# One logarithm and one exponential for the roots of three subtiles

## The diff under test

The statistics of Z, x1 and F of a subtile lie in one tile `rst` instead of three, and one batch b takes the roots of Z of subtile b, of x1 of subtile b-1 and of F of subtile b-2 in one logarithm and one exponential of two or three columns. At the end batches with fewer columns follow. The places of the steps in each engine's order are worked out from the batches.

```diff
+BATCH = [(b, b - 1 if b >= 1 else None, b - 2 if b >= 2 else None) for b in range(11)]
+BATCH += [(11, 10, None), (None, 11, 9), (None, None, 10), (None, None, 11)]
...
-                z_free = x + 1.2 + 5.6
-                dve.append((x + 1.2, "zstat", u[1]))
-                act.append((x + 1.2 + 4.0, "zroot", u[1]))
-                dve.append((x + 1.2 + 5.5, "x1", u[1]))
-                act.append((x + 1.2 + 10.0, "x1root", u[1]))
-                dve.append((x + 1.2 + 11.5, "ln3", u[1]))
-                sp.append((x + 1.2 + 12.5, "turn", u[1]))
...
-                f_free = x + 1.2 + 6.1
-                dve.append((x + 1.2, "fstat", u[1]))
-                act.append((x + 1.2 + 4.0, "froot", u[1]))
-                dve.append((x + 1.2 + 6.0, "final", u[1]))
...
+    for b, (z, x, f) in enumerate(BATCH):
...
+            at = max(end["O", z, 1], z_free)
+            dve.append((at + 1.0, "zstat", z))
...
+            dve.append((max(end["F", f, 1], f_free) + 1.0, "fstat", f))
+            at = max(at, end["F", f, 1], f_free)
+        act.append((at + 3.4, "roots", b))
+        if x is not None:
+            dve.append((at + 4.2, "ln3", x))
+            sp.append((at + 5.1, "turn", x))
+        if z is not None:
+            dve.append((at + 5.1, "x1", z))
+            z_free = at + 6.5
+        if f is not None:
+            dve.append((at + 8.3, "final", f))
+            f_free = at + 9.6
+            sp.append((at + 10.8, "store", f))
+            sp.append((at + 14.0, "resid", f + 4))
...
         def layer3(s):
-            xt = xst[:, s % 2, :]
-            V.wait_ge(s_xroot, s + 1)
+            xt = rst[:, 3 * ((s + 1) % 2) + 1, :]
+            V.wait_ge(s_root, s + 2)
...
+        def roots(b):
+
+            z, x, f = BATCH[b]
+            cols = []
+            if z is not None:
+                A.wait_ge(s_zstat, z + 1)
+                cols.append(3 * (z % 2))
+            if x is not None:
+                A.wait_ge(s_xstat, x + 1)
+                cols.append(3 * ((x + 1) % 2) + 1)
+            if f is not None:
+                A.wait_ge(s_fstat, f + 1)
+                cols.append(3 * (f % 2) + 2)
+            step = cols[1] - cols[0] if len(cols) > 1 else 1
+            st = rst[:, cols[0]:cols[-1] + 1:step, :]
+            A.activation(out=st[:, :, 14:15], in_=st[:, :, 13:14], func=AF.Ln, bias=cst[:, 0:1],
+                         scale=1.0).then_inc(s_rootlog, 1)
+            A.wait_ge(s_rootlog, b + 1)
+            A.activation(out=st[:, :, 15:16], in_=st[:, :, 14:15], func=AF.Exp, scale=-0.5).then_inc(s_root, 1)
```

More of the change, by code:

```diff
@@ L240, in make_order @@
             dve.append((x + 1.4, "negc", u[1]))
[L241 to L244, removed]
-                z_free = x + 1.2 + 5.6
-                dve.append((x + 1.2, "zstat", u[1]))
-                act.append((x + 1.2 + 4.0, "zroot", u[1]))
-                dve.append((x + 1.2 + 5.5, "x1", u[1]))
-                act.append((x + 1.2 + 10.0, "x1root", u[1]))
-                dve.append((x + 1.2 + 11.5, "ln3", u[1]))
-                sp.append((x + 1.2 + 12.5, "turn", u[1]))
[L252 to L255, removed]
-                f_free = x + 1.2 + 6.1
-                dve.append((x + 1.2, "fstat", u[1]))
-                act.append((x + 1.2 + 4.0, "froot", u[1]))
-                dve.append((x + 1.2 + 6.0, "final", u[1]))
-                sp.append((x + 1.2 + 9.0, "store", u[1]))
-                if u[1] + 4 < 16:
-                    sp.append((x + 1.2 + 12.0, "resid", u[1] + 4))
+    for b, (z, x, f) in enumerate(BATCH):
+        at = 0.0
+        if z is not None:
+            for eh in range(2):
+                dve.append((max(end["O", z, eh], z_free) + 0.2 + 0.1 * eh, "zadd", (z, eh)))
+            at = max(end["O", z, 1], z_free)
+            dve.append((at + 1.0, "zstat", z))
+        if f is not None:
+            for eh in range(2):
+                dve.append((max(end["F", f, eh], f_free) + 0.2 + 0.1 * eh, "fadd", (f, eh)))
+            dve.append((max(end["F", f, 1], f_free) + 1.0, "fstat", f))
[12 more added lines that the diff above has]
+            sp.append((at + 14.0, "resid", f + 4))
     for s in range(4):
@@ L446, in build_nc @@
     lnst = sb("lnst", [128, 2, 16], F32)
-    zst = sb("zst", [128, 2, 16], F32)
-    xst = sb("xst", [128, 2, 16], F32)
-    fst = sb("fst", [128, 2, 16], F32)
+    rst = sb("rst", [128, 6, 16], F32)
     sml = sb("sml", [128, 4, 2], F32)
@@ L557, in build_nc @@
     s_zstat = sem("s_zstat")
-    s_zlog = sem("s_zlog")
-    s_zroot = sem("s_zroot")
+    s_rootlog = sem("s_rootlog")
+    s_root = sem("s_root")
     s_x1 = sem("s_x1")
@@ L562, in build_nc @@
     s_xstat = sem("s_xstat")
-    s_xlog = sem("s_xlog")
-    s_xroot = sem("s_xroot")
     s_ln3 = sem("s_ln3")
@@ L569, in build_nc @@
     s_fstat = sem("s_fstat")
-    s_flog = sem("s_flog")
-    s_froot = sem("s_froot")
     s_fin = sem("s_fin")
@@ L969, in zstat @@
         def zstat(s):
-            st = zst[:, s % 2, :]
+            st = rst[:, 3 * (s % 2), :]
             for eh in range(2):
@@ L977, in x1 @@
         def x1(s):
-            st, xt = zst[:, s % 2, :], xst[:, s % 2, :]
-            V.wait_ge(s_zroot, s + 1)
+            st, xt = rst[:, 3 * (s % 2), :], rst[:, 3 * ((s + 1) % 2) + 1, :]
+            V.wait_ge(s_root, s + 1)
             V.wait_ge(s_res[s % 4], 16 * (s // 4 + 1))
@@ L984, in x1 @@
             V.wait_ge(s_x1, 2 * s + 1)
+            if s >= 2:
+                V.wait_ge(s_ln3, s - 1)
             for eh in range(2):
@@ L1009, in fstat @@
         def fstat(s):
-            st = fst[:, s % 2, :]
+            st = rst[:, 3 * (s % 2) + 2, :]
             for eh in range(2):
@@ L1017, in final @@
         def final(s):
-            st, x = fst[:, s % 2, :], xr[s % 4]
-            V.wait_ge(s_froot, s + 1)
+            st, x = rst[:, 3 * (s % 2) + 2, :], xr[s % 4]
+            V.wait_ge(s_root, s + 3 if s < 9 else s + 4)
             V.scalar_tensor_tensor(out=x[:], in0=ff[:], scalar=st[:, 15:16], in1=x[:],
@@ L1259, in scalar_engine @@
                 exp(key)
[L1260 to L1265, removed]
+            elif kind == "roots":
+                roots(key)
             elif kind == "zrow":
```

## The program it belongs to

```
a   = attn(layernorm(x))           # 16 heads of 64, causal, every 4th key left out; then @ Wp + bp
x1  = x + layernorm(a)             # a is called Z in the kernel
f   = layernorm(x1) @ W[idx] + b[idx]   # idx: argmax of logits plus Gumbel noise
out = x1 + layernorm(f)            # f is called F
# layernorm: (x - mean) / sqrt(var + 1e-5), x is (4, 4096, 1024), no weights
```

## Where the time went without the edit

| | |
|---|---|
| measured time, median of 3 | 772.43 us |
| profiled execution, its time | 773.7 us |
| its span on the slowest core | 772.6 us |
| TensorE (PE) busy | 671.6 us, 87% |
| ScalarE (ACT) busy | 529.3 us, 69% |
| VectorE (DVE) busy | 422.4 us, 55% |
| 640 to 680 us: PE, ACT, DVE busy | 38.64, 35.44, 32.58 of 40 us |
| 740 us to the end: PE, ACT, DVE busy | 17.43, 18.67, 23.95 us |

### One profiled run, no edit

The page is one execution under the profiler, slowest core; times in us unless marked ns, Lnnn a source line. Parts: engine busy times, 40 slices in busy tenths (PEclk is TensorE's granted clock), DMA queues, the critical chain, the costliest instruction groups (busy, mean ns, idle before and its releaser), DMA issues.

```text
span 772.6 us, 17090 instructions; the slowest of 8 cores (751.8 to 772.6 us)
## 1 busy us (share of the span) xinstructions
PE 671.6 (87%) x5716; PEld 254.3 (33%) x5716; DVE 422.4 (55%) x758; ACT 529.3 (69%) x710; POOL 135.9 (18%) x230
## 2 busy tenths in 40 slices
PE   2598879998999999899999849898999999999855
PEld 1354324343333343233323313222333333332322
DVE  3347556766564635533433213267766766986496
ACT  3243347454797787988787538888888888888246
POOL 1010012222211221112121411110110110750100
PEclk9999989999999999999999969999999999999988
DMA  9998469852754080317000250611223223142314
GB/s 169 174 198 181 103 147 161 193 135 46 133 118 97 17 152 15 58 29 109 25 8 16 47 92 1 179 28 44 69 88 94 80 85 98 34 132 84 118 33 136
DMA packets 78179, 72.00 MB, mean 93 GB/s; under 512 B 58512, under 2 KB 58768, under 8 KB 78096
## 3 DMA queue, kind: packets, MB, share of 16 engines
q1 hardware_dynamic: 72060, 59.50, 31.0%
q0 software_dynamic: 5664, 11.14, 9.9%
q10 hardware_dynamic: 372, 0.27, 0.1%
HBM read 60.68 MB, written 8.52 MB: 90 GB/s over the span
## 4 chain that ended last, share of the span: by engine, by line
PE 60%; issue 12%; ACT 12%; DVE 7%; DMA 6%; another core or an unknown queue 2%; ACTq 1%; POOL 0%; DVEq 0%; SPq 0%; POOLq 0%
PE sps L708 11%; PE yz L745 10%; ACT Pr L1189 9%; PE pj L649 9%; PE pj L665 8%; PE pj L658 6%; PE pj L693 4%; PE yz L763 4%; PE pj L684 4%; DMA wkb<-wk 3%; DMA zr<-zev 1%; PE yz L649 1%; PE yz L665 1%; PE yz L658 1%
## 5 line engine op out<-in xcount | busy, mean ns | idle before, releaser
L1189 ACT ACTIVATE Pr<-sps,negc 128x1024 bf16<-128x1024 f32 (+1 forms) x416 | 429.5, 1079 | 117.6 <-PE sps L710 97.7
L1301 POOL TENSOR_TENSOR Pr<-Pr,mk_sb 128x172 bf16<-128x172 bf16 x192 | 100.2, 541 | 506.6 <-ACT Pr L1189 506.4
L708 PE MATMUL sps<-QY,Ksb 64*128 64x512 bf16 (+2 forms) x480 | 137.4, 347 | 30.2 <-ACT Pr L1189 22.5
L710 PE MATMUL sps<-QY,Ksb 64*128 64x512 bf16 (+2 forms) x480 | 139.0, 350 | 0.0
L745 PE MATMUL yz<-Pr,Vsb 128*32 128x512 bf16 (+5 forms) x1920 | 127.3, 351 | 6.4 <-DVE yev L941 3.2
L763 PE MATMUL yz<-Pr,cbf 128*32 128x512 bf16 (+2 forms) x960 | 81.8, 346 | 0.0
L708 PEld LDWEIGHTS sps<-QY,Ksb 64*128 64x128 bf16 x480 | 35.7, 93 | 137.1 <-issue 134.3
L863 DVE TENSOR_TENSOR Vsb<-pj,bvb 128x512 bf16<-128x512 f32 x41 | 28.2, 688 | 75.2 <-PE pj L665 54.3
L658 PE MATMUL pj<-fmQ,wqb 128*128 128x512 bf16 x224 | 56.7, 397 | 6.4 <-DMA fmQ<-tok 4.5
L745 PEld LDWEIGHTS yz<-Pr,Vsb 128*32 128x32 bf16 x1920 | 31.5, 95 | 88.1 <-issue 86.4
L649 PE MATMUL pj<-fmA,wkb 128*128 128x384 bf16 x224 | 45.1, 343 | 9.8 <-DMA wkb<-wk 4.5
(11 more groups left out here) (182 smaller groups left out, 753.8 us busy)
## 6 DMA issues: line engine op xcount, KB each, us to landing
xin<-xkv SPq DMA_DIRECT2D x21, 512.0 KB, 4.4
xr<-xq SPq DMA_DIRECT2D x16, 512.0 KB, 3.3
zb<-zscr SPq DMA_DIRECT2D x62, 128.0 KB, 3.4
xin<-xq SPq DMA_DIRECT2D x12, 512.0 KB, 4.3
out<-xr SPq DMA_DIRECT2D x12, 512.0 KB, 2.7
wkb<-wk POOLq DMA_DIRECT2D x2, 1024.0 KB, 18.3
wvb<-wv POOLq DMA_DIRECT2D x2, 1024.0 KB, 16.5
wqb<-wq POOLq DMA_DIRECT2D x2, 1024.0 KB, 14.7
```

The source lines that it names most:

```text
L708: PE.matmul(sps[s % 2][:, 0, off:off + w], Ksb[0:64, g, hp, kc:kc + 128], QY[0:64, t, hp, n0:n0 + w], start=True, stop=True, tile_position ...
L710: mm = PE.matmul(sps[s % 2][:, 1, off:off + w], Ksb[64:128, g, hp, kc:kc + 128], QY[64:128, t, hp, n0:n0 + w], start=True, stop=True, tile ...
L1189: A.activation(out=Pr[:, s % 4, :, 0:wide], in_=sps[s % 2][:, :, 0:wide], func=AF.Exp, bias=negc[:, k:k + 1], scale=0.125).then_inc(s_exp, 1)
L1301: op = G.tensor_tensor(out=view, in0=view, in1=mk[:, j:j + 1, :].broadcast_to([128, 2, BAND]), op=ALU.mult)
```

## Forecast, written ahead of the run

TensorE, the fuller engine in the last tile's attention, could regain at most its 12.1 us of waits for exponentials. The count was 772.4 - 4 + 1 = 769.4 us; predicted 769.5 us, range 762 to 777.

## On the chip

Change in run time: +0.42%.

With the change the kernel took 774.32 us (median of 11 runs), before 771.18 us (median of 11 runs of the same comparison): a ratio of 1.0042, 95% interval 1.0025 to 1.0059. The ratio leaves out 5 of the 22 executions, in which the cores of one die ran slower at a lower clock. The kernel became slower by some 3 us, where 3 us less had been forecast.

The account below looks back on a forecast made before the run.

Parts of the forecast that it names:

- What ScalarE saves: Last query tile's attention: 21 fewer pairs of logarithm and exponential, 0.53 us each, bring TensorE 4 us less waiting.
- What the new order costs: Last query tile's attention: a batch and the exponentials behind it wait for its last statistics; 1 us taken back.
- The transpose "mostly hides": First-layer subtile: 1.7 us from root to the transpose's issue, against some 10 us of other TensorE products, mostly hides.
- The strongest way to lose: Z buffer frees later; TensorE stalls about 1.2 us in ten rounds, nothing gained: 784 us; over 2% slower: 0.05.

## Looking back

### Why the prediction was wrong

The main cause: a batch takes the roots of Z and x1 only when F's statistics are there too, and F's product ends last in each round. So x1 and the normalisation moved to the end of the round, right ahead of the TensorE work that needs what they release. From Z's statistics to the start of x1 it took 3.4 us before and 10.0 us after (median). With F's root taken out of the batch and put back at its old place, and Z and x1 still sharing theirs, this was 2.5 us, the last tile's attention fell from 230.5 to 224.4 us (227.2 before) and the kernel took 768.09 us, 0.9966 of the kernel before (0.9951 to 0.9982). The waits for the Z copy and the transpose were then zero. All waits below are TensorE's in the last tile's attention, medians of the cores, where nothing else is said.

- **What ScalarE saves.** Forecast: 21 fewer pairs of logarithm and exponential, 0.53 us each, bring TensorE back 4 us of waiting. This held in size. The waits for exponentials fell from 9.7 to 4.7 us, and a root of three columns took 0.30 and 0.21 us against 0.29 and 0.20 us for one column. The Trainium skill states in "ScalarE: Activation LUTs", under "Rules for kernel authors", about 0.3 us for an ACTIVATE plus 0.83 ns an element; the 0.30 us of the three-column logarithm agrees. Part of the 5 us may come from TensorE's new stalls, which also give ScalarE time: with F's root alone put back, and hardly a new stall, 11 fewer pairs brought 9.7 - 7.9 = 1.8 us, at which rate 21 pairs would bring 3.4 us (an estimate). With the change's order kept but each root by itself again, the last tile's attention took 233.1 us, so sharing is worth 233.1 - 230.5 = 2.6 us there and the new order costs 233.1 - 227.2 = 5.9 us.
- **What the new order costs.** Forecast: 1 us, for batches that wait for their statistics. This was the step that failed. The wait for the Z copy rose from 1.2 to 3.0 us, and those for the transpose (2.5 us) and the attention copy (2.3 us) were new: 6.6 us where 1 was counted. The forecast set the batch only against F's own root, which the batch places earlier (3.4 instead of 5.2 us behind F's product). Z's root, planned 5.2 us behind the output product before, now stands behind the whole F product that follows it, and of that the sum had nothing.
- **The transpose "mostly hides".** The forecast set 1.7 us, from the root to the issue of the transpose, against some 10 us of other products. It left out what comes ahead of the root (copy and statistics of F, then the large exponentials in ScalarE's queue) and what comes behind the issue. In one round, from the end of F's product to the transposed input took 9.6 us (620.53 to 630.12), of which 3.9 us lay between issue and first use, and TensorE ran out of other work after 7.9 us. Before, the transpose had been issued 21.5 to 25.7 us ahead of its first product; the change left 3.6 to 5.4 us, and with F's root alone put back it was 8.7 to 14.7 us, without a wait (third to tenth subtile, all cores). Such margins, not the length of one step, decide whether a delay hides.
- **The strongest way to lose.** The forecast did name the Z buffer that comes free later and TensorE's stalls for its copy, but at 784 us, in each of ten rounds and with nothing gained. On the slowest core there were five stalls of 1.1 to 1.9 us, three of them for the Z copy, and the gain did come. With Z's root alone put back the Z-copy wait was 1.2 us again and the transpose wait 2.6 us; with x1's root alone put back the transpose wait was zero and the Z-copy wait 3.9 us. So there were two separate late steps, and only one of them had been named as a danger.
- **Why the attention copy too.** It stands in VectorE's queue behind the late steps of the batch. The late x1 is the one that counts: with Z's root alone put back this wait was zero, though F's last step still hung on a shared root; with x1's root alone put back it was 1.9 us. The Trainium skill states in "TensorE: Matmul & The Clock Gate", under "Architectural detail: the array is 16× 32×32, not 1× 128×128", that VectorE's queue is strictly first in, first out. The trace agrees: a copy of Z whose product was through by 664.14 us began at 669.08 us, when x1 of the subtile before had ended.

What stays open: the waits for exponentials fell by 4.9 us, the three others rose by 6.6 us, and waits for the masks by 0.4 us. That is 2.1 us of the 3.2 us by which the last tile's attention grew. The rest goes in part with TensorE's clock. On six of the eight cores the granted clock fell from 2.4 to 1.2 GHz for a short stretch, each time right after a new wait of 1.66 to 1.87 us. On the two cores where it fell twice TensorE was busy 2.7 to 2.8 us longer than before (213.7 us) with the same work, and its waits on other engines and DMAs, 11.4 us before in all, grew by only 0.7 to 1.1 us. On a core where it held and whose records are whole TensorE was busy 213.6 us and its waits grew by 3.4 us, while the last tile's attention grew by 2.8 us. With F's root alone put back the clock held on every core. Why it fell after some waits and not after others as long stays open, and what the falls cost by themselves was not tried.

### What to carry to other kernels

When several small operations are shared in one, the shared one takes the time of its last input; list for each result how long ahead of its reader it used to come, and share only those whose readers come later than the last input. Here x1's root could wait for Z's: its transpose was still issued 8.7 to 14.7 us ahead of its first use, and sharing that pair alone made the kernel 0.3% faster. Neither could wait for F's. When an engine's saved time shows up as more idle time on that engine, look at what its neighbours now wait for, above all buffers and in-order queues that the new order passes through. A stall of TensorE can cost more than its length: here its granted clock fell to half after some of them.

### What the hardware showed beside

Some VectorE operations took longer while GpSimd worked on bias rows (660.8 to 675 us on one core): the normalisation 1.26 us instead of 0.82, x1's product and sum 2.05 instead of 1.28. The Trainium skill states in "SBUF — State Buffer", under "SBUF: two separate sides", that VectorE and GpSimd share a pair of ports which one instruction holds to its end, among others when VectorE has two inputs in SBUF and GpSimd reads SBUF. The trace agrees in kind for x1's step, which reads two such inputs. Not every such step was slower: F's product and sum at 669.68 us reads two as well, beside GpSimd's work, and took 1.27 us. No run here took GpSimd's work away.
